# Multiplying zeros in the gaps of a recurrence's steps, and the order of two waits

**Profiler page.** The page is one execution under the profiler, slowest core; times in us unless marked ns, Lnnn a source line. Parts: engine busy times, 40 slices in busy tenths (PEclk is TensorE's granted clock), DMA queues, the critical chain, the costliest instruction groups (busy, mean ns, idle before and its releaser), DMA issues.

```text
span 120.5 us, 3755 instructions; the slowest of 8 cores (118.4 to 120.5 us)
## 1 busy us (share of the span) xinstructions
PE 93.5 (78%) x1472; PEld 76.5 (63%) x1472; DVE 62.4 (52%) x287; ACT 58.6 (49%) x264; POOL 25.5 (21%) x63
## 2 busy tenths in 40 slices
PE   5969975778999993799869998959666868778920
PEld 1557865668997772676749988848544646556300
DVE  0044442121144464534484353337899999999710
ACT  4012122332247555454535463677687979787000
POOL 2000133222145643234134352343000000000000
PEclk9999999555579999555555699999999999999998
DMA  3970000000000000000000000000000000013000
GB/s 120 220 179 10 0 0 5 0 0 0 5 0 11 0 0 5 0 5 3 0 0 5 0 5 0 5 0 0 5 5 0 0 0 0 5 46 113 23 0 11
DMA packets 1461, 2.38 MB, mean 20 GB/s; under 512 B 160, under 2 KB 800, under 8 KB 1440
## 3 DMA queue, kind: packets, MB, share of 16 engines
q1 hardware_dynamic: 1440, 2.10, 6.5%
HBM read 1.58 MB, written 0.52 MB: 17 GB/s over the span
## 4 chain that ended last, share of the span: by engine, by line
PE 38%; DVE 30%; ACT 15%; issue 7%; POOL 5%; POOLq 1%
PE acc L240 21%; DVE mixed L567 15%; PE gates_bank L240 10%; POOL gated L224 5%; ACT h L400 3%; PE acc L277 3%; PE acc L280 3%; ACT h L448 3%; ACT h L470 3%; DVE gated L575 3%; ACT gate L413 3%; DVE slopes L580 2%; DVE acc L547 2%; DVE moves L598 1%; ACT squares L409 1%
## 5 line engine op out<-in xcount | busy, mean ns | idle before, releaser
L240 PE MATMUL gates_bank<-h,w1h_sb 128*64 128x128 f32 x512 | 40.1, 298 | 9.3 <-ACT h L470 7.8
L240 PEld LDWEIGHTS acc<-h,second_sb 128*64 128x64 f32 x688 | 32.3, 173 | 16.3 <-issue 8.2
L240 PE MATMUL acc<-h,second_sb 128*64 128x32 f32 x688 | 35.3, 252 | 9.3 <-DVE acc L547 4.1
L240 PEld LDWEIGHTS gates_bank<-h,w1h_sb 128*64 128x64 f32 x512 | 31.3, 150 | 13.3 <-issue 9.8
L567 DVE SCALAR_TENSOR_TENSOR mixed<-h,leak,gated 128x64 f32<-128x64 f32 x128 | 31.4, 291 | 15.0 <-POOL gated L224 14.6
L400 ACT ACTIVATE h<-acc 128x64 f32<-128x64 f32 x42 | 9.4, 225 | 26.1 <-PE acc L240 25.8
L470 ACT ACTIVATE h<-mixed 128x64 f32<-128x64 f32 x80 | 16.5, 225 | 7.1 <-DVE mixed L567 6.5
L547 DVE COPY acc<-xw 128x64 f32<-128x64 f32 x45 | 9.9, 224 | 16.4 <-ACT h L400 14.6
L448 ACT ACTIVATE h<-mixed 128x64 f32<-128x64 f32 x48 | 9.6, 224 | 12.1 <-DVE mixed L567 11.8
L224 POOL TENSOR_TENSOR gated<-gate,z 128x256 f32<-128x256 f32 x16 | 11.7, 732 | 12.5 <-ACT gate L413 12.5
L413 ACT ACTIVATE gate<-gates_bank 128x256 f32<-128x256 f32 x32 | 12.2, 381 | 0.0
(11 more groups left out here) (56 smaller groups left out, 51.3 us busy)
## 6 DMA issues: line engine op xcount, KB each, us to landing
first_sb<-first_dram SPq DMA_DIRECT2D x1, 388.0 KB, 3.0
second_sb<-second_dram SPq DMA_DIRECT2D x1, 384.0 KB, 5.1
out_dram<-out_cols SPq DMA_DIRECT2D x3, 128.0 KB, 1.9
third_sb<-third_dram SPq DMA_DIRECT2D x1, 256.0 KB, 5.8
w1z_sb<-w1z_dram SPq DMA_DIRECT2D x1, 256.0 KB, 6.9
w1h_sb<-w1h_dram SPq DMA_DIRECT2D x1, 256.0 KB, 7.1
out_dram<-out_cols SPq DMA_DIRECT2D x2, 64.0 KB, 2.3
```

The costliest lines, as they stand in the source:

```text
L240: done = nc.tensor.matmul(out_rows[TILE * i:TILE * (i + 1)], w[:, c, o * P + TILE * i:o * P + TILE * (i + 1)], rows, start=start, stop=Fal ...
```

**Old kernel.**

| what | before |
|---|---|
| median of 3 runs | 122.24 us |
| the profiled execution's own time | 122.32 us |
| span of its slowest core (core 4) | 120.5 us |
| spans of the 8 cores | 118.4 to 120.5 us |
| granted TensorE clock, mean by core | 0.855 to 0.894 |
| busy on core 4: PE, DVE, ACT, POOL | 93.5, 62.4, 58.6, 25.5 us |
| chain that ended last: PE, DVE, ACT, issue, POOL | 38, 30, 15, 7, 5% |
| PE waits for `h` of ScalarE in `recur0` | 4.0 us, 11 times |
| PE waits for the seed of VectorE in `recur0` | 5.4 us, 10 times |
| the 8 matmuls of zeros at the start, 512 columns each | 3.6 us busy |

**Computes.**

```python
# x: (4, 512, 256); cond: (4, 256); all fp32
def layer0(x, h0, Wx, Wh, b):            # scan over the 512 times
    xw = x @ Wx + b
    h[t] = tanh(xw[t] + h[t-1] @ Wh)

def layer1(h0, z, W, b, alpha):          # W split into Wh, Wz
    gate = sigmoid(h[t-1] @ Wh.T + z[t] @ Wz.T + b)
    h[t] = tanh(h[t-1] * (1 - alpha) + gate * z[t])

z = x + layer0(x, cond, Wx0, Wh0, b0)
out = z + layer1(cond, z, W1, b1, alpha)
```

**Modification.** After each step t = -7 to 30 of the first layer (and after the products of t >= 3), `keep_going` waits for the seed of step t+1 and then multiplies zeros: 448 columns of bf16 into the unused part of that step's PSUM bank, twice for t < 3, once from t = 3. In `recur0` the wait for `h0_known` now stands before the wait for `seeded0`. In `mix` the wait for the state (`starts_ready` or `h1_ready`) of the first half now stands before the wait for the gated product. The helper that the fills resemble, `fill`, was there and is run only 8 times at the start.

```diff
             def recur0(t):
+                pe.wait_ge(h0_known, h0_done(t - 1))
                 pe.wait_ge(seeded0, t + LEAD)
-                pe.wait_ge(h0_known, h0_done(t - 1))
                 for o in range(NC):
...
+            def keep_going(t, times):
+
+                if t + 1 < L0_STEPS:
+                    pe.wait_ge(seeded0, t + 1 + LEAD)
+                    for _ in range(times):
+                        nc.tensor.matmul(acc0[(t + 1) % 2][:, NC * SPANS:BANK], idle[:, 0:P], idle[:, 0:BANK - NC * SPANS],
+                                         start=False, stop=False, skip_group_check=True)
...
+                if n > 6:
+                    keep_going(t, 2 if t < 3 else 1)
...
             def mix(n, k):
-                if n > 4:
-                    dve.wait_ge(gated_here, STEPS * (n - 5) + k + 1)
-                elif k % PIECE == 0:
-                    dve.wait_ge(gated_ready, job(n, k // PIECE))
                 for c in range(NC):
                     if k == 0:
                         dve.wait_ge(starts_ready, NC * (n - 1) + c + 1)
                     else:
                         dve.wait_ge(h1_ready, h1_done(n, k - 1, c))
+                    if c == 0 and n > 4:
+                        dve.wait_ge(gated_here, STEPS * (n - 5) + k + 1)
+                    elif c == 0 and k % PIECE == 0:
+                        dve.wait_ge(gated_ready, job(n, k // PIECE))
                     nc.vector.scalar_tensor_tensor(...)
```

**After the run.** Change in run time: +6.0%.

The changed kernel took 129.8 us (median of 4 runs, 129.7 to 129.9) against 122.4 us before in the same session: ratio 1.060, 95% interval 1.056 to 1.064. It is slower by 7.4 us.

What follows compares the result with a forecast made beforehand. The prediction took one serial chain through TensorE, ScalarE and VectorE as the bound, with TensorE often at 1.2 GHz. It summed 122.2 - 4.4 (start) + 5.5 (round 2) - 0.3 (round 3) = 123.0 us, range 117.5 to 126.5.

Steps and rivals of the forecast that it cites:

- Round 2: Second layer's round 2: zeros and gate product held until the next seed, clock falling after some 3 of 7 steps; loses 5.5 us.
- Round 3: Round after round 2, taken as bound by GpSimd's gates: about even, -0.3 us in the sum, gain of 1 if clock is up.
- The start: First layer alone, 12 steps: zeros hold 2.4 GHz, 8 steps of about 1.0 us and 4 of about 1.2; gains 4.4 us.
- The order of waits: TensorE: last-ending wait written first starts it 0.05 us after ScalarE, against 0.14; VectorE: nothing measurable from round 5 on.
- The strongest way to the other side: Zeros hold 2.4 GHz all through round 2, which loses only 1.8 us, and round 3 gains 1: 118.6 us.

**Why the prediction was wrong.**

The forecast was 123.0 us with a range of 117.5 to 126.5 and slower at 50%; the kernel took 129.8. The main cause of the slowdown was seen, but its price and its reach were put too small, and round 3 of the second layer was called even, which it was not.

- **The main cause.** The kernel became slower because TensorE now waits for the seed of step t+1 before the gate products of step t; that wait alone costs some 6 us, and wait and zeros from t = 3 on together 11.8 (129.8 against 118.0), of which the zeros before t = 3 and the orders of waits win back 4.4. In round 2 of the second layer that seed is the last link of the step (recurrence, tanh, square, slope, seed), so a product that used to run in its shadow moves onto the chain. With this wait alone, and not a zero multiplied, the kernel took 127.3 us against 120.8 for the two swapped orders alone; with zeros kept to the steps before t = 3, adding the wait turned 118.0 into 124.1 us. The step of round 2 at the low clock (1.2 GHz) is 2.19 us before, 3.05 with the wait, 3.54 with wait and zeros. The Trainium skill, "PSUM — Partial Sum Buffer", section "Engine vs sequencer instructions", says that matmuls start and complete in program order; the trace agrees: the product starts 0.49 us after the zeros and the recurrence 0.91 us after the product.
- **Round 2, forecast +5.5 us, measured +7.1.** Two terms were too small. The step was put at 2.44 us at the high clock and 3.38 at the low one; it took 2.52 and 3.54. At the high clock the zeros made the difference: from their start to the product behind them it is 0.30 us, not 0.20. At the low clock it is 0.49 and not 0.39, but most of the miss is a slip: the forecast's own terms (2.19 + 0.39 + 0.92) give 3.50, not 3.38. And the clock was to fall after three of seven steps; so it did on three cores, but on the other five, the slowest among them (at about 46 us), it fell after at most two.
- **Round 3, forecast -0.3 us, measured +3.5.** This is the step that failed, and over half of the miss of 6.8 us. I took GpSimd's gates as the bound. At the high clock that is near the truth: a step takes 1.32 us with zeros, and 0.98 and about 1.6 in turn without them. But TensorE entered the round at 1.2 GHz and stayed there until about 73 us. The first recurrence behind the scan that ends round 2 came 2.04 us after it and not 0.64, since seed, zeros and product now stand ahead of it: 1.4 us. In the next two steps recurrence, zeros and product fill TensorE, 2.34 us a step against 1.73: 1.2 us. The other 0.9 us came in the steps behind them, where TensorE is 98% busy (9.84 of 10.0 us from 73 to 83 us). With zeros only before t = 3 the round took 12.0 us by the median of the cores; the wait added alone makes that 14.3; the zeros alone make it 15.1, but 12.9 to 18.8 by core, the longest where the clock was low.
- **The start, forecast -4.4 us, measured -2.9.** The mechanism held: two matmuls of zeros per step kept 2.4 GHz through the stage of the first layer alone, and the kernel with zeros in the steps before t = 3 only took 118.0 us. But the 12 steps that were to take 12.8 us instead of 17.2 took 14.0: eight of about 1.09 us and not 1.0, as the zeros fill the gap that the order of waits would have shortened, and four of 1.32 and not 1.2, as TensorE is full from t = 3 on (0.98 without the zeros there). In round 1, which I had left out of the sum, two steps take 2.64 us against 2.48.
- **The order of waits.** That a wait that ends last is cheaper when written first held where no zeros follow: 0.06 against 0.15 us from tanh to matmul, a step of 0.98 against 1.07 us, and 120.8 us for both swaps alone (ratio 0.989). In the changed kernel this gain is gone: recurrence to zeros 0.59 us and zeros to the next recurrence 0.48 us add up to 1.07 again, since the zeros fill the gap. On VectorE the swap was to do nothing measurable from round 5 on. That was wrong, though small: rounds 5 to 7 took 18.79 to 18.82 us on the eight cores before and 18.26 to 18.30 in every kernel with the new order, 0.5 us won with VectorE as good as full (busy 18.65 of 19.0 us before, from 85 to 104 us). In rounds 1, 3 and 4 the swap costs 0.08 us wherever GpSimd's gate ends last (0.11 against 0.03 us from its end to VectorE), which I had not priced.
- **The strongest way to the other side** (zeros hold 2.4 GHz all through round 2, 118.6 us) did not come about with the placed wait. Without that wait, the same zeros in the product's own bank did nearly that: all eight cores kept 2.4 GHz from 44 to 58 us, a step took 1.87 and 2.13 us in turn, and the time was about 119.9 us by its ratio of 0.979 (median 120.9).

Why the clock fell in round 2 despite the zeros stays open. The placed wait gathers zeros, product and recurrence in one block and leaves TensorE idle for 1.13 us in one piece, where the spread order has pauses of 0.33 and 0.59 us. Spread, the same zeros kept all eight cores at 2.4 GHz from 44 to 58 us; gathered, none (granted clock 0.54 to 0.78). The long pause is not needed for the fall: with wait and zeros behind the products, core 6 had pauses of 0.66 and 0.71 us at the high clock and fell to 1.2 GHz at about 47 us.

Why the wait is there at all: the zeros go to the bank that VectorE has to seed. The Trainium skill, "PSUM — Partial Sum Buffer", section "PSUM bank collisions raise a hardware error", says that TensorE's write and another engine's access to one bank, in the same partitions, collide even at other addresses. No run here shows such a collision. The zeros that went to the bank of the product, which TensorE fills next anyway, needed no new wait.

**What to carry to other kernels.**

Work that only fills time must not bring a wait with it: in an engine that works in order, everything behind the filler inherits that wait, so send it where no new wait is needed. Behind the real work of the step it costs less than ahead of it (127.0 against 129.8 us here), but still more than none. Price filler stage by stage and at both clocks: it is nearly free where the engine idles, and costs up to its full length where the engine is full, above all at the low clock, where one matmul of zeros held TensorE for 0.49 us and not 0.30. Of two waits ahead of one instruction, write the one that ends last first (here 0.09 us a step on TensorE), and check which one that is for each stage.

**What the runs showed that I had not expected.**

- The order of two waits is worth 0.09 us on TensorE (0.15 to 0.06) and 0.08 us on VectorE where GpSimd's gate ends last (0.11 against 0.03). Where VectorE makes the gated products itself and is nearly full, putting the wait for the state first won 0.5 us in three rounds (18.8 to 18.3 us).
- 448 columns of zeros in bf16 between two fp32 products take 0.30 us at 2.4 GHz, where 448 columns of a long row of equal fp32 matmuls take 0.20 us by the row of 64 (3.71 us); two of them one after the other take 0.48 us.
- With TensorE 90% busy (6.30 of 7.0 us) at 1.2 GHz the clock of the changed kernel's slowest core stayed low from 66 to 73 us, and then rose under the same work.
- Zeros in a stage where TensorE is full make the time uncertain: with them in the product's own bank, round 3 took 12.9 us on the cores that kept 2.4 GHz and 18.8 on one that did not.
